# A limit of three gathers in flight in the edge stage of a graph network kernel

**Profiler page.** How to read it: one execution, slowest core, us unless ns; L and a number is a source line. 1 busy time by engine, 2 the same in 40 slices (tenths; PEclk the granted TensorE clock), 3 DMA queues, 4 the chain that set the end, 5 groups by cost and what they waited for, 6 DMA issues and landing times. The chain is left out here.

```text
span 3686.7 us, 65436 instructions
## 1 busy us (share of the span) xinstructions
PE 2868.0 (78%) x19380; PEld 2060.2 (56%) x19380; DVE 2567.8 (70%) x4498; ACT 1238.4 (34%) x2823; POOL 1348.6 (37%) x1333
## 2 busy tenths in 40 slices
PE   0685899999999999968838995399999997971093
PEld 0242555655555555646625663179988997761052
DVE  6684878788787878866516654679899896753811
ACT  0221455555555555540101110145445453210010
POOL 2467566666666666622130703330000001212203
PEclk9996999999999999988859997599999998975597
DMA  3225899889898889841124221000000001001012
GB/s 126 56 60 144 233 258 263 253 253 257 262 258 255 251 253 263 258 110 37 47 55 123 92 67 43 17 8 11 11 11 10 11 10 29 22 24 21 15 51 59
DMA packets 249530, 422.89 MB, mean 115 GB/s; under 512 B 57865, under 2 KB 161689, under 8 KB 249250
## 3 DMA queue, kind: packets, MB, share of 16 engines
q0 software_dynamic: 89584, 230.84, 22.6%
q1 hardware_dynamic: 156448, 184.93, 16.9%
q10 hardware_dynamic: 3344, 5.11, 0.4%
HBM read 507.09 MB, written 150.66 MB: 178 GB/s over the span
## 5 line engine op out<-in xcount | busy, mean ns | idle before, releaser
L1038 POOL DMA_INDIRECT edge_kv<-scratch_kv,edge_idx x784 | 810.1, 1033 | 461.7 <-DVE edge_vals L1136 246.7
L1382 PE MATMUL edge_ps_o<-edge_vals,edge_onehot 128*128 128x264 f32 x1568 | 438.8, 403 | 9.5 <-issue 1.3
L2644 PE MATMUL msg_ps_o<-all_fp,msg_at 125*123 125x256 bf16 x3375 | 431.9, 276 | 15.3 <-ACT msg_at L2675 11.2
L1063 DVE TENSOR_TENSOR edge_prod<-edge_ps_q,edge_kv 128x512 f32<-128x512 f32 x392 | 260.7, 683 | 241.9 <-PE edge_ps_q L1298 227.2
L1248 ACT ACTIVATE edge_rows<-edge_ps_o 128x264 f32<-128x264 f32 x784 | 292.5, 392 | 310.6 <-PE edge_ps_o L1382 297.4
L2644 PEld LDWEIGHTS msg_ps_o<-all_fp,msg_at 125*123 125x123 bf16 x3375 | 369.5, 137 | 21.2 <-ACT msg_at L2675 13.6
L1382 PEld LDWEIGHTS edge_ps_o<-edge_vals,edge_onehot 128*128 128x128 f32 x1568 | 259.0, 189 | 171.3 <-ACT edge_rows L1248 119.3
L1176 ACT ACTIVATE edge_hid<-edge_ps_h,edge_b 128x512 f32<-128x512 f32 x392 | 247.8, 683 | 215.8 <-PE edge_ps_h L1267 215.8
L1298 PE MATMUL edge_ps_q<-edge_qw,edge_slots 128*128 128x256 bf16 x2352 | 303.7, 281 | 4.4 <-DMA edge_qw<-scratch_qc 4.3
L1298 PEld LDWEIGHTS edge_ps_q<-edge_qw,edge_slots 128*128 128x128 bf16 x2352 | 220.9, 100 | 127.4 <-issue 93.5
L2734 DVE TENSOR_TENSOR msg_lom<-all_colb,msg_lo_t 128x1500 bf16<-128x1500 bf16 (+1 forms) x180 | 268.6, 1492 | 22.5 <-DVE msg_x L2778 3.7
(11 more groups left out here) (497 smaller groups left out, 5198.6 us busy)
## 6 DMA issues: line engine op xcount, KB each, us to landing
edge_qw<-scratch_qc SPq DMA_DIRECT2D x980, 192.0 KB
scratch_part<-edge_rows SPq DMA_DIRECT2D x196, 396.0 KB
scratch_part<-edge_rows SPq DMA_DIRECT2D x196, 132.0 KB
edge_sgb<-scratch_seg SPq DMA_DIRECT2D x98, 256.0 KB, 5.1
edge_ef<-in_edge_t_dram SPq DMA_DIRECT2D x98, 256.0 KB
ffn_w<-in_L_ffn_w_dram SPq DMA_DIRECT2D x18, 1024.0 KB, 7.7
edge_kv<-scratch_kv,edge_idx POOLq DMA_INDIRECT x784
scratch_kv<-tab_kvrow SPq DMA_DIRECT2D x25, 250.0 KB
```

The source lines that it names most:

```text
L1038: pool.indirect_dma_start(kv[p][:, t, :], None, K.kv_d, bass.IndirectOffsetOnAxis(ap=idx[p][:, t:t + 1], axis=0)).then_inc(rows_in[p][q], 16)
L1063: dve.tensor_tensor(prod[:, 2 * h:2 * h + 2, :], ps_q[h][:].rearrange("e (t d) -> e t d", t=2), kv[pp][:, s * QT + 2 * h:s * QT + 2 * h + ...
L1382: pe.matmul(ps_o[t % 2][:, 0:RW], onehot[q % 2][:, t, :], vals[q % 2][:, t, :], start=True, stop=True).then_inc(out_done, 1)
L2644: m = pe.matmul(ps_o[gl % 3][0:GR, 0:D], at[gl % 3][:, h, :], K.fp[:, h, k, :], start=h == 0 and k == 0, stop=h == NT - 1 and k == 2)
```

**Timings so far.**

| quantity | value |
|---|---|
| time, median of 3 runs | 3693.73 us (3686.95 to 3695.6) |
| profiled execution, own time | 3688.48 us |
| its span in the profile | 3686.7 us |
| TensorE (PE) busy in the span | 2868.0 us, 78% |
| VectorE (DVE) busy | 2567.8 us, 70% |
| ScalarE (ACT) busy | 1238.4 us, 34% |
| GpSimd (POOL) busy | 1348.6 us, 37% |
| gathers of key and value rows | 784, mean 1033 ns of POOL each |
| software queue of the gathers | 230.84 MB, 22.6% of the 16 DMA engines' span |
| queue of SyncE | 184.93 MB, 16.9% |

**Reference program.**

```python
Q = (h @ Wq).reshape(n, H, HD)
K = (h @ Wk).reshape(n, H, HD)
V = (h @ Wv).reshape(n, H, HD)
score = jnp.einsum('ehd,ehd->eh', Q[dst], K[src]) / np.sqrt(HD)
score = score + jax.nn.relu(efeat @ W1 + b1) @ W2 + b2
m = jax.ops.segment_max(score, dst, num_segments=n)
ex = jnp.exp(score - m[dst])
denom = jax.ops.segment_sum(ex, dst, num_segments=n)
alpha = ex / denom[dst]
out = jax.ops.segment_sum(alpha[:, :, None] * V[src], dst, num_segments=n)
```

**Patch.** Each of the 32 tiles in the two buffers has a semaphore of its own. Before POOL starts a gather, it waits until the third gather before it has landed; a no-op carries that wait. The waits at a group's start refer to the last tiles of the other buffer. VectorE's products wait for the two tiles that they read, instead of the four of their quarter.

```diff
-        rows_in = [[sem(f"rows_in{p}{q}", kept=K.kept) for q in range(NQ)] for p in range(2)]
+        rows_in = [[sem(f"rows_in{p}_{t}", kept=K.kept) for t in range(GT)] for p in range(2)]
...
+            LAG = 3
+
+            def landed(it, p, t):
+
+                if t >= 0:
+                    pool.wait_ge(rows_in[p][t], 16 * (it + 1))
+                elif p:
+                    pool.wait_ge(rows_in[0][t], 16 * (it + 1))
+                else:
+                    wait(pool, rows_in[1][t], 16 * it)
+
             def turn(it):
                 for p in group_parts(it):
                     G = 2 * it + p
                     pool.wait_ge(idx_ready, G + 1)
                     for q in range(NQ):
                         wait(pool, vals_ready, (G - 2) * NQ + q + 1)
-                        pool.nop(nofuse=True)
                         for t in range(q * QT, (q + 1) * QT):
+                            landed(it, p, t - LAG)
+                            pool.nop(nofuse=True)
                             pool.indirect_dma_start(kv[p][:, t, :], None, K.kv_d,
                                                     bass.IndirectOffsetOnAxis(ap=idx[p][:, t:t + 1], axis=0)
-                                                    ).then_inc(rows_in[p][q], 16)
+                                                    ).then_inc(rows_in[p][t], 16)
...
-                if h == 0:
-                    dve.wait_ge(rows_in[pp][s], QT * 16 * (g + 1))
+                for t in (2 * h, 2 * h + 1):
+                    dve.wait_ge(rows_in[pp][s * QT + t], 16 * (g + 1))
```

**Estimate beforehand.** The prediction took TensorE to bound the edge stage, with the limit of three gathers slowing it: some 750 gathers at 0.08 us more, about 60 us on top of 3694 us, giving 3754 us, range 3682 to 3930 us.

**Outcome.** The kernel now needs 4.9% more time.

The changed kernel takes 3876.48 us (median of 8 runs, 3859.66 to 3883.76) against 3696.38 us before, run beside it (median of 8 runs, 3686.95 to 3700.89). The ratio is 1.0487, with a 95% interval of 1.0468 to 1.0506: about 180 us slower. The profiled execution has a span of 3875.8 us.

A forecast was written before the change was run, and what follows sets the result against it.

The forecast's parts named there:

- the right sign: For the whole kernel the prediction was a loss of about 60 us: slower 0.56, the same 0.36, faster 0.08.
- some 750 of them as held back: In the edge stage, nearly all 784 gathers were to pay 0.08 us more each, about 60 us.
- nothing to win: In the edge stage TensorE is busy 186.67 of 200 us and isn't waiting for transfers that gathers hold up; little gain.
- The bound: With three gathers in flight, POOL keeps one per 1.59 us only if a gather lands within 4.8 us of its start.
- The landing was estimated from gathers of other stages: Edge-stage gather: about 4.0 us, plus 0.47 for the second half of the bytes, plus 0.5 for queueing, about 5.0 us.
- the division of the landing by three: In the edge stage, a landing of about 5.0 us with three in flight was to give one gather per 1.67 us.
- the stated range: For the whole kernel's time, 3682 to 3930 us around a forecast of 3754 us.
- a larger loss: In the edge stage, 0.3 us more of landing per gather would add 75 us.

**Why the forecast had the right sign and a third of the size.**

**The main cause.** With three gathers in flight the edge stage can't start gathers as fast as TensorE uses them. In the middle of the stage a gather was started every 200 / 126 = 1.59 us before and every 200 / 106 = 1.89 us after. There are 784 gathers, and the forecast counted some 750 of them as held back. The last gather's start moved from 1596.6 to 1803.5 us, 207 us later, and the kernel from 3696.4 to 3876.5 us. The same code with six in flight instead of three took 3695.2 us, a ratio of 0.9999 to the kernel before. With three in flight and half the bytes in each gather (a kernel that leaves out half of each row) it took 3690.2 us.

**What held.** TensorE set the pace of the stage and nobody waited for a gather, so there was nothing to win: right. The bound was also right: POOL keeps its pace only if the cycle of a gather, from its start to the start of the third after it, is at most 3 x 1.59 = 4.8 us. The landing was estimated from gathers of other stages at about 5.0 us from its start; measured gather by gather it is 4.7 us in the mean and 4.4 in the median (3.2 to 8.5; 759 of the 784 gathers). That estimate was even a little high.

**What failed.** The step that went wrong is the division of the landing by three. The forecast took a gather's cycle to be its landing: 5.0 us, one gather per 1.67 us, 0.08 us more for each of 750 gathers, 60 us. The cycle is 3 x 1.89 = 5.7 us: 4.69 us of landing in the mean, and 0.99 us from the landing to the start of the gather that waited for it. The forecast had no term for this gap. By the landing alone, 4.69 / 3 = 1.56 us, three in flight would in the mean have kept the pace of 1.59 us; with the gap it is (4.69 + 0.99) / 3 = 1.89 us. So each gather paid 0.30 us and not 0.08, times 750 about 225 us, where the last start moved by 207 us. With two in flight the kernel took 4271.1 us: one gather per 2.41 us, where the landing alone gives 3.98 / 2 = 1.99 us and landing and gap give 2.40 us. No run takes the gap away, so its price is worked out from the traces. The gap has two parts.

- From the landing to the next start at least 0.75 us pass. From 1000 to 1300 us of the changed kernel's trace the gap is known for 155 gathers, and in 95 it is 0.75 to 0.81 us, in the median 0.76 us. With two in flight 104 of 122 lie there, with the same median.
- POOL starts gathers in their order and one at a time, 1.24 us apart at the least. In 48 of the 155 the gap is over 0.9 us, and in 47 of these the landing came while POOL was still writing the gather before.

That the measured time still lies in the stated range is luck as far as the reason goes: what the forecast named for a larger loss was a longer landing, and the landing was shorter than it assumed.

The mean landing hides a spread: 116 of the 759 took more than 6 us. Three such follow each other in these starts of POOL in the changed kernel (start us, us, idle before and what ended it), with the landing of the first of them behind:

```profile
1022.48 0.95 POOL L1050 DMA_INDIRECT edge_kv<-scratch_kv,edge_idx  x1 [1.64 <-issue]
1023.73 0.95 POOL L1050 DMA_INDIRECT edge_kv<-scratch_kv,edge_idx  x1 [0.30 <-issue]
1024.98 0.95 POOL L1050 DMA_INDIRECT edge_kv<-scratch_kv,edge_idx  x1 [0.30 <-issue]
1029.83 0.94 POOL L1050 DMA_INDIRECT edge_kv<-scratch_kv,edge_idx  x1 [3.90 <-DMA edge_kv<-scratch_kv,edge_idx]
1031.60 0.94 POOL L1050 DMA_INDIRECT edge_kv<-scratch_kv,edge_idx  x1 [0.82 <-issue]
1032.84 0.95 POOL L1050 DMA_INDIRECT edge_kv<-scratch_kv,edge_idx  x1 [0.30 <-issue]
...
DMA to landing us min/median/max: 6.6/6.6/6.6
```

The gather of 1022.48 us landed 6.59 us later, at 1029.07, and the next start came at 1029.83, after POOL had stood idle for 3.90 us. The two gathers behind it landed 7.1 us after their starts, and the next two starts came 0.76 and 0.79 us after these landings. In the kernel before, no engine waited for a gather between 500 and 1540 us, so such a landing stayed hidden behind POOL's lead.

**How the wait reached the end.** VectorE's products wait for the tiles that they read: 196.3 us between 500 and 1540 us, none before. The scores, the exponents and then the weighted values of the group come behind them, and TensorE waits there: for the exponents 128.3 us in 34 waits between 500 and 1540 us, and before 55.6 us in 40. It is busy for 168.49 of 200 us instead of 186.67.

**The rivals.** The added instructions (32 semaphores, a no-op and a wait for each gather, waits by tile on VectorE) are not the cause: with six in flight all of them run and the time is that of before. A shortage of bandwidth isn't either: the DMA engines are busy for 0.77 of the stretch after and for 0.90 before. With two in flight the kernel took 4271.1 us, a cycle of 2 x 2.41 = 4.8 us with a mean landing of 4.0 us. If the gathers had only queued behind each other, fewer in flight would have landed in proportion sooner and the time would have stayed. TensorE also ran at a lower granted clock (0.90 instead of 0.97 in the stretch), but that didn't set the pace of the gathers: POOL waited only 1.9 us for buffers, so nothing behind it held it back.

**What stays open.** What makes some landings 6 to 8 us long wasn't tried; just before the one shown, SyncE had issued edge features and segments, 256 KB each. Nor was it tried which part of the 0.76 us the no-op takes. What follows the stage is 9 us shorter after than before, 2047.5 us instead of 2056.7 from the start of the last weighted values. With two in flight it is 2047.6 us, with four and six 2056.8 and 2058.1; the reason stays open.

**What to carry to other kernels.**

A limit on transfers in flight has a pace of its own: (landing + hand-over to the next start) / number in flight, and that must stay under the pace of the engine that needs the data, with room for the slowest landings. Here 4.7 us + 0.76 us asks for more than three at one per 1.59 us; four were nearly enough (ratio 1.0043) and six were free. Before holding an engine back, look whether anybody waits for what its transfers hold up; here nobody did.

**What the runs showed of the hardware.**

The landing of a gather grows far less than the number that may be in flight: 4.0, 4.7, 5.3 and 5.1 us in the mean with two, three, four and six. With three in flight and half the bytes in each it is 3.7 us, 1.0 us less. The Trainium skill, on the page "DMA: Bandwidth & Descriptors", section "Anatomy of one DMA — SWDGE (gpsimd) path", gives a transfer of this path a fixed cost of about 2.0 us, mostly the completion, plus the bytes at 436 GB/s; for 256 KB that makes an estimate of 2.6 us, and 0.3 us less for half the bytes. The traces agree that the fixed part is the larger, as far as half the bytes took off a fifth. But every landing of 256 KB here is longer than 2.6 us, 3.2 us at the least, with some 0.95 us of descriptor writing by POOL within it, and the half of the bytes is worth more than 0.3 us.

TensorE's granted clock fell as it waited more: 0.97 in the stretch from 1000 to 1200 us before (a mean; the upper level, 2.4 GHz, nearly all the time), 0.90 with three in flight and 0.84 with two (more of the time at the lower level, 1.2 GHz), and the mean query matmul went from 281 to 301 and 333 ns. With six in flight it is 0.97 again. It goes with the waits and not with the limit as such: with half the bytes, the limit of three still in place, the clock is 0.97 as well.
